# Residual added on TensorE as two fp32r products of parts made by GpSimd, in place of one fp32 product

**Profiler page.** How to read it: one execution, slowest core, us unless ns; L and a number is a source line. 1 busy time by engine, 2 the same in 40 slices (tenths; PEclk the granted TensorE clock), 3 DMA queues, 4 the chain that set the end, 5 groups by cost and what they waited for, 6 DMA issues and landing times. The chain is left out here.

```text
span 1940.9 us, 24376 instructions
## 1 busy us (share of the span) xinstructions
PE 1716.9 (88%) x7730; PEld 1040.2 (54%) x7730; DVE 1496.8 (77%) x2750; ACT 823.0 (42%) x1377; POOL 687.8 (35%) x419
## 2 busy tenths in 40 slices
PE   7888868776899995997688888888989999999998
PEld 2232323222677874886233333333768778778786
DVE  7999999999866666731788888884876766776678
ACT  5647464443323554321367777776531111111112
POOL 4898989996264554301130000000031321330200
PEclk7998999999999997999699999999989999999999
DMA  5334242331049996844443333330010000000002
GB/s 150 96 114 132 87 133 84 103 86 63 8 158 360 414 414 246 272 184 178 122 119 95 91 91 90 91 87 3 1 46 21 33 33 1 33 33 1 1 1 87
DMA packets 110702, 211.63 MB, mean 109 GB/s; under 512 B 18907, under 2 KB 35675, under 8 KB 109681
## 3 DMA queue, kind: packets, MB, share of 16 engines
q1 hardware_dynamic: 105457, 193.30, 30.5%
q0 software_dynamic: 5120, 16.78, 2.6%
HBM read 144.95 MB, written 62.65 MB: 107 GB/s over the span
## 5 line engine op out<-in xcount | busy, mean ns | idle before, releaser
L2011 DVE TENSOR_REDUCE att_top<-att_first 128x1 f32<-128x512 f32 x512 | 332.3, 686 | 72.3 <-PE att_first L1891 64.8
L560 DVE TENSOR_TENSOR_SCAN ssm_h<-ssm_da,ssm_dbx 128x512 f32<-128x512 f32 x256 | 305.3, 1210 | 7.3 <-ACT ssm_da L423 7.1
L293 POOL TENSOR_TENSOR ssm_dbx<-ssm_u,ssm_bbc 128x2048 f32<-128x2048 f32 x63 | 285.2, 4527 | 45.4 <-DVE ssm_h L560 43.7
L647 PE MATMUL ssm_y<-ssm_hc,all_ident 128*128 128x512 f32 x396 | 225.9, 659 | 68.7 <-DVE ssm_hc L509 62.8
L1973 ACT ACTIVATE att_prob<-att_second 128x1024 f32<-128x1024 f32 x256 | 248.0, 1022 | 89.3 <-PE att_second L1911 84.1
L423 ACT ACTIVATE ssm_da<-ssm_dt,ssm_minus_a 128x512 f32<-128x512 f32 x256 | 176.7, 690 | 194.9 <-DVE ssm_h L560 194.5
L2266 POOL TENSOR_TENSOR pairs_raw<-pairs_raw,pairs_scales 128x512 f32<-128x512 f32 x42 | 42.2, 1040 | 491.5 <-DMA pairs_raw<-in_w 491.5
L2396 ACT ACTIVATE ffn_silu<-ffn_pg 128x256 f32<-128x256 f32 x112 | 43.2, 386 | 407.6 <-PE ffn_pg L129 407.6
L1891 PE MATMUL att_first<-att_ks,att_qs 48*128 48x512 f32 x512 | 134.4, 514 | 63.5 <-DVE att_top L2011 48.6
L127 PE MATMUL ffn_pg<-pairs_wh,last_XH 128*128 128x512 f32 x448 | 176.7, 394 | 1.7 <-PEq L2069 1.7
L128 PE MATMUL ffn_pg<-pairs_wl,last_XH 128*128 128x512 f32 x448 | 176.6, 394 | 0.0
(11 more groups left out here) (329 smaller groups left out, 3571.6 us busy)
## 6 DMA issues: line engine op xcount, KB each, us to landing
all_X<-in_w SPq DMA_DIRECT2D x29, 769.0 KB, 10.6
ssm_bbc<-brow_dram SPq DMA_DIRECT2D x64, 256.0 KB, 4.1
ssm_cbs<-crow_dram SPq DMA_DIRECT2D x58, 256.0 KB, 3.5
att_qs<-qk_dram SPq DMA_DIRECT2D x192, 64.0 KB, 2.2
att_ks<-qk_dram SPq DMA_DIRECT2D x192, 64.0 KB, 2.2
sorted_x<-ssm_zero SPq DMA_DIRECT2D x47, 256.0 KB, 3.7
sorted_y<-exp_y SPq DMA_DIRECT2D x47, 256.0 KB, 10.9
mlps_raw<-in_w SPq DMA_DIRECT2D x14, 769.0 KB, 10.0
```

The source lines that it names most:

```text
L293: nc.gpsimd.tensor_tensor(dbx[:, n % 2], u[:, n // STATE % 2], bbc[:, n % RING, :].unsqueeze(1).to_broadcast([P, KC, NB]), ALU.mult).then_ ...
L560: nc.vector.tensor_tensor_scan(h[:, n % 2, c, :], da[:, i % 2, :], dbx[:, n % 2, c, :], 0.0, ALU.mult, ALU.add).then_inc(h_ready, 1)
L647: pe.matmul(y[:, c, :], g.ident[:], hc[:, k % 2, :], start=(m == 0), stop=(m == STATE - 1)).then_inc(y_own, 1)
L2011: nc.vector.tensor_reduce(top[w % 2][:, qt, item:item + 1], p_first[first_place(m) % FIRSTS][:], AX.X, ALU.max).then_inc(max_done, 1)
```

**Old kernel.**

| what | value |
|---|---|
| time, median of 3 (lowest to highest) | 1944.57 us (1944.07 to 1945.84) |
| the profiled execution: its own time, its span | 1942.65 us, 1940.9 us |
| granted TensorE clock, mean | 0.956 |
| PE, DVE, ACT, POOL busy in the whole span | 88%, 77%, 42%, 35% |
| first record of the stage | 1346.12 us |
| granted clock, 1346 to 1354 us, and 1354 to 1418 us | 0.57, 1.00 |
| 1378 to 1386 us: PE, DVE, ACT, POOL busy | 8.00, 7.14, 4.04, 0.00 us |
| DVE idle before the statistics of a tile, waiting for PE, steady | 0.27 to 0.30 us |
| the same, all tiles of the stage | 8.2 us in 11 waits |
| statistics: first start, last start (16 tiles) | 1354.7 us, 1420.9 us |
| POOL, 128x512: high part, low part (elsewhere in the kernel) | 0.62 us, 1.30 us |

**Reference program.**

```python
def _layernorm(x, axis=-1, eps=1e-05):
    m = jnp.mean(x, axis=axis, keepdims=True)
    v = jnp.var(x, axis=axis, keepdims=True)
    return (x - m) / jnp.sqrt(v + eps)

# _L1_attn_ref ends with
out = out.transpose(0, 2, 1, 3).reshape(B, S, HIDDEN)
return jnp.einsum('bse,oe->bso', out, w_o)

x = _layernorm(x + _L1_attn_ref(x, ...), axis=-1)      # the residual add of this case
x = _layernorm(x + _L1_ffn_ref(x, ...), axis=-1)
```

**Change tried.** POOL copies the identity into an fp32r tile once, and makes for each tile of x a high part in fp32r and the low part that is left. They go into two buffers used in turn; from the third tile on POOL waits for the product of two tiles earlier. PE waits for the low part and multiplies both parts by the rounded identity, where it multiplied x by the identity in fp32.

```diff
+        ones = sb("ones", [P, P], F32R)
+        old_hi, old_lo = (sb(n, [P, 2, DIM], F32R) for n in ("old_hi", "old_lo"))
...
-                pe.matmul(po[t % RING][:], g.ident[:], g.X[:, t, :], start=True, stop=False)
+                if t == 0:
+                    pe.wait_ge(ones_ready, 1)
+                pe.wait_ge(old_lo_ready, t + 1)
+                pe.matmul(po[t % RING][:], ones[:], old_hi[:, t % 2, :], start=True, stop=False)
+                pe.matmul(po[t % RING][:], ones[:], old_lo[:, t % 2, :], start=False, stop=False)
...
+        @block.gpsimd
+        def _(pool):
+            pool.tensor_scalar(ones[:], g.ident[:], 1.0, 0.0, ALU.mult, ALU.add).then_inc(ones_ready, 1)
+            for t in range(TILES):
+                if t >= 2:
+                    pool.wait_ge(product, t - 1)
+                pool.tensor_scalar(old_hi[:, t % 2, :], g.X[:, t, :], 1.0, 0.0, ALU.mult, ALU.add).then_inc(old_hi_ready, 1)
+                pool.wait_ge(old_hi_ready, t + 1)
+                pool.tensor_tensor(old_lo[:, t % 2, :], g.X[:, t, :], old_hi[:, t % 2, :].bitcast(F32),
+                                   ALU.subtract).then_inc(old_lo_ready, 1)
```

More of the change, by code:

```diff
@@ L2089, in out_and_normalise @@
         xh_ready, xl_ready, factor_ready = sem("xh_ready"), sem("xl_ready"), sem("factor_ready")
+        ones_ready, old_hi_ready, old_lo_ready = sem("ones_ready"), sem("old_hi_ready"), sem("old_lo_ready")
         block = ctx.enter_context(nc.Block())
```

**Estimate beforehand.** With PE relieved, a DVE and ACT loop of 4.35 us was taken as the output stage's period. Savings of 1.3 us over the tiles and about 0.8 us at the start, summed as about 2.2 us, gave 1942.4 us, range 1939.5 to 1946.5.

**After the run.** Change in run time: +0.33%.

The kernel became slower. Its median is 1950.0 us (1947.35 to 1952.88), against 1944.07 us (1938.39 to 1948.29) for the kernel before: 5.9 us more, a ratio of 1.0033 with a 95% interval of 1.0025 to 1.0042. The profiled execution took 1949.64 us with a span of 1947.8 us; before it was 1942.65 and 1940.9 us. The mean granted clock is 0.957 and was 0.956.

The account below looks back on a forecast made before the run.

Parts of the forecast that it names:

- the loop of DVE and ACT: Output stage: ACT's quantising delays the next tile's square root, which DVE needs before the next quantising; new period 4.35 us.
- The step that failed: Output stage: POOL's work begins with the statistics and ends just as the centring begins; no loss counted in the sum.
- The rival: Output stage: POOL holds up DVE's centring 0.3 us a tile; period 4.65 us, about 1946.7 us; slower by over 0.2%: 0.12.
- 64.9 us: Output stage, first to last statistics: one early step at 3.95 us and fourteen at 4.35 us, against 66.2 us before.
- The sum without collisions: Whole kernel: shorter statistics stretch plus the saving on the first tile, about 2.2 us less.
- its two terms, 1.3 and 0.8 us: Output stage: 1.3 us less from first to last statistics, about 0.8 us saved on the first tile at low clock.
- PE's saving: Output stage: fp32 residual product of about 0.86 us becomes two fp32r steps of 0.47 us, relieving PE 0.4 us a tile.
- the 0.8 us expected at the start of the stage: Output stage, first tile: it runs at the low clock, where exchanging the product saves about 0.8 us.
- POOL was waited for at the start: Output stage start: forecast said POOL's parts are done about when the first transpose is split, so POOL isn't waited for.

**Why the prediction was wrong.**

It gave 1942.4 us, a range of 1939.5 to 1946.5 us and a chance of 0.12 to slower by over 0.2%. The measured median is 1950.0 us, 5.9 us above the kernel before.

**The main cause.** POOL's new operations hold up two four-column DVE operations that have their inputs in SBUF, the block scale and the factor. They took 0.561 and 0.224 us on average, against 0.161 and 0.162 us before, 7.4 us more over 16 tiles, and both lie in the loop of DVE and ACT that sets the pace. With POOL's split into parts left out from the third tile on they were back at 0.16 us, the 15 periods from the first to the last statistics took 64.4 us in place of 71.8 us, and the kernel took 1942.7 us. With all the work kept and only POOL's start moved to DVE's statistics it took 1941.42 us; with the start moved to right before the scale, 1954.49 us (the kernel before: 1943.56 us beside them).

**The step that failed.** The prediction said that POOL's work begins with the statistics and ends just as the centring begins, and so its sum has no term for a DVE operation that POOL holds up; that term measured 7.4 us. The place of POOL's work was read from the trace of before, where PE's product ends as DVE starts its statistics. But the same prediction said that PE would be relieved and DVE and ACT set the pace. Then PE runs ahead of DVE, and POOL, which PE's product starts, runs ahead with it: it began at 1377.21 us, the statistics at 1379.53 us, 2.3 us later. So the end of its 2 us falls on the scale or the factor. The new place of POOL's work had to be taken from the new pace and not from the old trace. With the fp32 product kept and the split added, PE still set the pace, POOL began 0.55 us ahead of the statistics, and the time was that of before, 1943.51 us against 1943.56 us: the scale took 0.16 us, and the 0.13 us by which the factor was held on average went into DVE's wait for PE.

**The rival named the right two engines and the wrong operation.** It took the centring to be at risk, at 0.3 us a tile and 1946.7 us in all. (By the old trace POOL's 1.9 us do reach 0.3 us into it, for it begins 1.6 us after the statistics.) The centring reads PSUM and took 0.81 us in every trace, also with POOL's low part running beside it all the time. The trace of before already showed the kind that is held: a tensor_scalar from SBUF of 914 ns beside POOL and 344 ns without it. It even showed the same instruction as the scale, on two columns in place of four, in the MLP (first 1442 to 1456 us, beside POOL, then 1475 to 1489 us, without it), which the prediction didn't use:

```profile
L2425 DVE TENSOR_SCALAR ffn_scale<-ffn_amax 128x2 f32<-128x2 f32 x3 | 1.3, 422 | 0.1
...
L2425 DVE TENSOR_SCALAR ffn_scale<-ffn_amax 128x2 f32<-128x2 f32 x3 | 0.5, 169 | 0.1
```

The Trainium skill, "SBUF — State Buffer", section "Who interferes with whom", names the kinds: a DVE instruction in a 2-port mode, tensor_scalar among those that can enter one, or with two SBUF inputs beside a GpSimd instruction that reads SBUF, contends with GpSimd: whichever starts first keeps the shared ports for its whole instruction, and the other is blocked. By that section a DVE instruction with at most one SBUF input outside these modes doesn't contend, nor does a tensor_reduce. The traces agree: held were the tensor_scalar from SBUF (up to 1.26 us) and the tensor_tensor with two SBUF inputs (up to 1.10 us); not held were the centring out of PSUM (0.81 us), the maxima (0.69 us), the low part that DVE makes from one PSUM and one SBUF input (0.68 us) and the reciprocal between scale and factor (0.18 us). A small size is no protection, for the hold lasts until the other operation ends.

**What was right.** Only a small part of what PE saves can reach the end, because a loop through DVE and ACT needs 4.35 us: without collisions (the split left out, or started by DVE's statistics) the period measured 4.35 us, and the 15 periods took 64.4 us in both where 64.9 us had been worked out; the last one was 3.9 us. The sum without collisions, 2.2 us less (its two terms, 1.3 and 0.8 us, add up to 2.1), agrees with the kernel whose POOL starts at the statistics: 1941.42 against 1943.56 us, though its interval (0.9982 to 1.0002) does not exclude no gain. PE's saving was put too high: two residual products took 0.57 us from the first to the next product (1383.53 to 1384.10 us), not 0.47 us, so that about 0.3 us a tile was saved and not 0.4 us. It changed nothing, since PE wasn't the limit. Of the 0.8 us expected at the start of the stage, where the clock is low, 0.3 us arrived. Two kernels started the stage at 1346.7 us with a clock of 0.79 in the first window: that with the fp32 product and the split took 7.75 us to the first statistics, that with the fp32r products and the moved wait 7.44 us. At the low clock the exchange itself saved 0.9 us there (from the start of the residual product to the second projection product 2.26 against 1.36 us), but then six projection products ran at the slow step of 0.43 us, where it had been about three. And POOL was waited for at the start, against what was said: in the second of these kernels its first low part was ready at 1348.93 us, about 0.2 us behind DVE's.

**What to carry to other kernels.**

When a change takes the pace from one engine to another, everything started by the relieved engine moves in time; lay its work over the new critical engine's tile before pricing it. Helper work on GpSimd beside a busy VectorE belongs under operations that read PSUM or reduce, and its start should hang on an event of VectorE, the engine it can disturb. Look for held operations by comparing the mean time of the smallest ones: four columns that take 0.56 us, where they took 0.16 us, are a sign.

**What the runs showed of the hardware that was not expected.**

A VectorE operation can be held across several GpSimd operations. In the unchanged attention stage of the kernel after, a tensor_scalar of 16 columns took 3.46 us:

```profile
1005.07 3.46 DVE L2019 TENSOR_SCALAR att_minus<-att_top 128x16 fp32r<-128x16 f32 x1
...
1001.06 7.43 POOL L2296 TENSOR_TENSOR pairs_wl<-pairs_raw,pairs_wh 128x512 fp32r<-128x512 f32 x6
```

Six POOL operations of about 1.24 us run back to back from 1001.06 to 1008.49 us, and the DVE operation ends with the last of them, at 1008.53 us; it got no turn between them. In the stage of the change POOL waits for its own high part before it starts the low part, which leaves a gap of 0.08 us, and there DVE did get its turn: with POOL started by DVE's maxima, the high part ended at 1392.55 us, the low part started at 1392.63 us, and the scale that began at 1392.36 us took only 0.22 us. The same attention operation took 0.17 us in the trace of before and 0.16, 2.45, 0.93 and 1.47 us in those of the four experiments, in code that none of them changed. Each time that it was held, it ended within 0.04 us of the last of the six POOL operations, and its length depended on when it happened to start. So such a collision comes and goes between traces without any change to its code. Whether it moves the start of a later stage wasn't tested; the stage of the change started at 1346.1 to 1349.6 us in the six traces, and such a difference should not be put down to a change behind it.
